# Three by-key score banks in turn, and by-key and by-query halves interleaved, in a fused attention tower

### Which function is being tuned?

```python
qkv = (x @ qkv_w + qkv_b).reshape(Bw, Nw, 3, nh, dh)
q, k, v = (qkv[:, :, 0], qkv[:, :, 1], qkv[:, :, 2])
attn = jnp.einsum('bnhd,bmhd->bhnm', q * scale, k)
bias = jnp.transpose(rpb_table[rel_idx], (2, 0, 1))
attn = jax.nn.softmax(attn + bias[None], axis=-1)
out = jnp.einsum('bhnm,bmhd->bnhd', attn, v).reshape(Bw, Nw, Cd)
return out @ proj_w + proj_b
```

### What does the change do?

The by-key halves take banks 4, 5 and 6 in turn over all halves of all heads, so that each half waits for the exponential three halves earlier, and each half waits for one of the two counters only. On TensorE the order within a tile becomes: by-key half 1 of s, by-query half 0 of s, `values`, by-query half 1 of s, by-key half 0 of s + 1 (in tile 2 of a head `values` comes behind all four). The wait for the row maximum of tile s - 2 now stands ahead of the by-query half 0, and the signal to VectorE is on half 1. As 64 halves of a group of four heads don't divide by 3, the loop's body holds three groups. GpSimd's split waits for the last row maximum last, no longer for two other counters behind it.

```diff
@@ -311,8 +311,8 @@
         S1A, S2A, PVB = 0, 4, 7
 
 
-        def key_bank(s, j):
-            return S2A + (2 if j else s % 2)
+        def key_bank(head, s, j):
+            return S2A + (NT * 2 * head + 2 * s + j) % 3
 
 
         Q_TERMS = (slice(0, 3), slice(3, 6, 2), slice(4, 5))
@@ -625,10 +625,10 @@
                 pool.sem_inc(corner_seen, 1)
                 gp.tensor_scalar(nmax[:, v, 0:1], nmax[:, v, 0:1], corner_max[:, v:v + 1], None, ALU.min
                                  ).then_inc(max_seq, 1)
+                pool.wait_ge(max_turned[v], g2 + 1)
+                pool.wait_ge(max_seq, k + 1)
                 pool.wait_ge(s1_reduced[0], g * (NT // 2) + NT // 2)
                 pool.wait_ge(s1_reduced[1], g * (NT // 2) + NT // 2)
-                pool.wait_ge(max_turned[v], g2 + 1)
-                pool.wait_ge(max_seq, k + 1)
 
                 def step(n, ins):
                     ins.then_inc(max_seq, 1)
@@ -789,7 +789,7 @@
                 act.wait_ge(o_stored[v % 2], it * 32 + 16 * (-1, 0, 0, 1)[u] + 1)
                 A.activation(o_t[:, v % 2, :], ps[:, PVB, 0:2 * P], ACT.Copy).then_inc(o_copied[v], 1)
 
-            def attend_act(it, first, last):
+            def attend_act(it, group, first, last):
                 for u in range(RING):
                     g = it * RING + u
                     for s in range(NT):
@@ -798,7 +798,7 @@
                             if j == 0:
 
                                 act.wait_ge(pv_done[s % 4], g * (NT // 4) + (s // 4 + 1))
-                            A.activation(probs[:, s % 4, HALF * j:HALF * (j + 1)], ps[:, key_bank(s, j), :],
+                            A.activation(probs[:, s % 4, HALF * j:HALF * (j + 1)], ps[:, key_bank(group * RING + u, s, j), :],
                                          ACT.Exp).then_inc(exp_done[j], 1)
                             if (s, j) == (2, 0) and not (first and u == 0):
                                 output_copy(it, g, u)
@@ -806,10 +806,11 @@
                             act.wait_ge(gap_ready, 1)
                             A.activation(e_gap[:, TILES[0]], gap[:, TILES[0]], ACT.Exp).then_inc(e_gap_ready, 1)
 
-            attend_act(0, True, False)
-            with act.Fori(1, G // RING - 1) as it:
-                attend_act(it, False, False)
-            attend_act(G // RING - 1, False, True)
+            attend_act(0, 0, True, False)
+            with act.Fori(1, G // RING - 1, 3) as it:
+                for n in range(3):
+                    attend_act(it + n, 1 + n, False, False)
+            attend_act(G // RING - 1, G // RING - 1, False, True)
             output_copy(G // RING, G, 0)
 
             def gelu(k):
@@ -1391,14 +1392,14 @@
                 return mm(ps[:, bank + j, :], q_ring[rows, u, P * s:P * (s + 1)],
                           k_ring[rows, u, HALF * j:HALF * (j + 1)], start=True, stop=True)
 
+            def scores_lower(g, s, u):
+
+                pe.wait_ge(s1_reduced[s % 2], g * (NT // 2) + s // 2)
+                scores_by_query(g, s, u, 0)
+
             def scores_upper(g, s, u):
 
-                pe.wait_ge(s1_reduced[s % 2], g * (NT // 2) + s // 2)
-                scores_by_query(g, s, u, 1)
-
-            def scores_lower(g, s, u):
-
-                scores_by_query(g, s, u, 0).then_inc(s1_ready, 1)
+                scores_by_query(g, s, u, 1).then_inc(s1_ready, 1)
 
             for at in range(2):
                 score(at)
@@ -1463,15 +1464,15 @@
             pe.wait_ge(v_pad_ready, B)
 
 
-            def scores_by_key(s, u, j):
+            def scores_by_key(head, s, u, j):
 
                 corner = s == NT - 1 and j == 0
                 rows = slice(UPPER * j, UPPER * j + MAXROWS)
-                last = mm(ps[:, key_bank(s, j), :], k_ring[rows, u, P * s:P * (s + 1)],
+                last = mm(ps[:, key_bank(head, s, j), :], k_ring[rows, u, P * s:P * (s + 1)],
                           q_ring[rows, u, HALF * j:HALF * (j + 1)], start=True, stop=not corner)
                 if corner:
                     for i in range(PARTS):
-                        last = mm(ps[:, key_bank(s, j), 0:P], x_ring[:, u, i, :], flip_b[:, :], start=False,
+                        last = mm(ps[:, key_bank(head, s, j), 0:P], x_ring[:, u, i, :], flip_b[:, :], start=False,
                                   stop=(i == PARTS - 1))
                 last.then_inc(s2_ready, 1)
 
@@ -1568,9 +1569,9 @@
                       (2, 4): [(project_attention, 2)], (2, 6): [(turn_norm, 0)], (2, 7): [(logits, 0)],
                       (3, 1): [(turn_logits, 0)], (3, 4): [(turn_norm, 1)]}
 
-            def attend_pe(it, first, last):
+            def attend_pe(it, group, first, last):
                 for u in range(RING):
-                    g = it * RING + u
+                    g, head = it * RING + u, group * RING + u
                     ahead = not (last and u >= RING - 2)
                     start, end = first and u == 0, last and u == RING - 1
                     v = (u + 1) % RING
@@ -1580,20 +1581,27 @@
                                    (it + (u + 2) // RING) * (16 * N_OPERANDS) + 16 * N_OPERANDS)
                     if start:
                         pe.wait_ge(max_rows[u][0], N_MAX_ROWS)
-                        scores_by_key(0, u, 0)
+                        scores_by_key(head, 0, u, 0)
                     for s in range(NT):
 
-                        if s == NT - 1 and not end:
-                            pe.wait_ge(max_rows[v % 2][0], it * (2 * N_MAX_ROWS) + ((u + 1) // 2 + 1) * N_MAX_ROWS)
                         if s == 0:
                             pe.wait_ge(max_rows[u % 2][1], it * (2 * N_MAX_ROWS) + (u // 2 + 1) * N_MAX_ROWS)
-                        for j in range(2):
-                            pe.wait_ge(exp_done[j], g * NT + (s + 1))
-                        scores_by_key(s, u, 1)
-                        if s + 1 < NT:
-                            scores_by_key(s + 1, u, 0)
-                        elif not end:
-                            scores_by_key(0, v, 0)
+                        pe.wait_ge(exp_done[0], g * NT + (s + 1))
+                        scores_by_key(head, s, u, 1)
+
+                        def next_by_key():
+                            pe.wait_ge(exp_done[1], g * NT + (s + 1))
+                            if s + 1 < NT:
+                                scores_by_key(head, s + 1, u, 0)
+                            elif not end:
+                                pe.wait_ge(max_rows[v % 2][0],
+                                           it * (2 * N_MAX_ROWS) + ((u + 1) // 2 + 1) * N_MAX_ROWS)
+                                scores_by_key(head + 1, 0, v, 0)
+
+                        if ahead:
+                            scores_lower(g + 2, s, (u + 2) % RING)
+                        else:
+                            next_by_key()
                         if s == 0 and not start:
                             values(it, g - 1, NT - 2, (u - 1) % RING)
                         if s == 1 and not start:
@@ -1602,16 +1610,17 @@
                             values(it, g, s - 2, u)
                         if ahead:
                             scores_upper(g + 2, s, (u + 2) % RING)
-                            scores_lower(g + 2, s, (u + 2) % RING)
+                            next_by_key()
                         if s == 2:
                             values(it, g, 0, u)
                         for stage, b in WITHIN.get((u, s), []) if last else []:
                             stage(b)
 
-            attend_pe(0, True, False)
-            with pe.Fori(1, G // RING - 1) as it:
-                attend_pe(it, False, False)
-            attend_pe(G // RING - 1, False, True)
+            attend_pe(0, 0, True, False)
+            with pe.Fori(1, G // RING - 1, 3) as it:
+                for n in range(3):
+                    attend_pe(it + n, 1 + n, False, False)
+            attend_pe(G // RING - 1, G // RING - 1, False, True)
             for m in (NT - 2, NT - 1):
                 values(G // RING - 1, G - 1, m, RING - 1)
 
```

### What does the profiler show before the change?

One profiled execution on the slowest core, in us unless ns is written; L12 is line 12 of the kernel. 1 busy time (PEld: TensorE's weight loads), 2 busy tenths in 40 slices (PEclk: granted clock), 3 DMA queues, 4 the chain that ended last, 5 costly groups with the idle time before them and its releaser, 6 DMA issues.

```text
span 541.4 us, 13018 instructions
## 1 busy us (share of the span) xinstructions
PE 508.7 (94%) x4152; PEld 170.5 (31%) x4156; DVE 448.7 (83%) x625; ACT 360.7 (67%) x643; POOL 101.1 (19%) x229
## 2 busy tenths in 40 slices
PE   7999898668999999999999999999998889999996
PEld 6233233221333333333333333333332332242221
DVE  2658687967999999999999999999999577787753
ACT  2011222456899998999999999999998576536442
POOL 9821013134010010100101011010110531211100
PEclk9999999965999999999999999999999899999999
DMA  7920269483233232332323223232243001000000
GB/s 248 269 74 2 54 209 253 128 242 118 58 92 82 69 88 77 88 82 68 88 72 90 80 73 83 72 92 79 75 135 93 22 12 44 12 19 2 19 21 19
DMA packets 53185, 47.39 MB, mean 88 GB/s; under 512 B 26298, under 2 KB 41123, under 8 KB 53155
## 3 DMA queue, kind: packets, MB, share of 16 engines
q1 hardware_dynamic: 53154, 47.00, 31.7%
HBM read 30.80 MB, written 16.70 MB: 88 GB/s over the span
## 4 chain that ended last, share of the span: by engine, by line
PE 77%; DVE 12%; issue 4%; ACT 2%; DMA 2%; POOL 1%; SPq 1%; DVEq 0%; POOLq 0%; ACTq 0%
PE ps L1485 23%; PE ps L1391 13%; PE ps L1470 11%; PE ps L1634 6%; PE ps L1660 6%; PE ps L1324 4%; PE ps L1313 4%; DVE nmax L927 4%; DVE gated L952 2%; PE ps L1474 1%; PE ps L1647 1%; DVE qk_rest L992 1%; ACT probs L801 1%; PE ps L1536 1%; PE ps L1293 1%
## 5 line engine op out<-in xcount | busy, mean ns | idle before, releaser
L801 ACT ACTIVATE probs<-ps 128x512 f32<-128x512 f32 x512 | 278.8, 598 | 36.5 <-PE ps L1470 24.3
L927 DVE TENSOR_REDUCE nmax<-ps 128x1 f32<-128x1024 f32 x210 | 241.7, 1214 | 8.2 <-PE ps L1391 7.6
L1485 PE MATMUL ps<-probs,v_ring 128*32 128x256 f32 x2048 | 165.3, 396 | 0.3 <-ACT o_t L790 0.3
L1470 PE MATMUL ps<-q_ring,k_ring 51*128 51x512 bf16 x512 | 102.4, 387 | 5.7 <-DMA q_ring<-maxima 3.7
L1391 PE MATMUL ps<-k_ring,q_ring 48*128 48x512 bf16 x480 | 95.5, 392 | 0.4
L1485 PEld LDWEIGHTS ps<-probs,v_ring 128*32 128x32 f32 x2048 | 40.7, 108 | 61.6 <-issue 32.7
L1223 DVE TENSOR_TENSOR probs<-probs,ps 128x1024 f32<-128x1024 f32 x32 | 39.0, 1220 | 20.0 <-PE ps L1647 13.6
L820 ACT ACTIVATE probs<-ps,wide_w 128x1024 f32<-128x1024 f32 x32 | 35.1, 1114 | 27.8 <-PE ps L1634 26.4
L1391 PEld LDWEIGHTS ps<-k_ring,q_ring 48*128 48x128 bf16 x480 | 23.2, 93 | 95.7 <-issue 64.4
L641 POOL TENSOR_TENSOR max_p<-nmax,zeros 128x8 bf16<-128x8 f32 x32 | 6.5, 202 | 249.3 <-DVE nmax L927 235.9
L952 DVE SCALAR_TENSOR_TENSOR gated<-ps,v_s,gamma_sb 128x1024 f32<-128x1024 f32 x32 | 40.7, 1281 | 14.1 <-PE ps L1313 13.6
(11 more groups left out here) (177 smaller groups left out, 404.3 us busy)
## 6 DMA issues: line engine op xcount, KB each, us to landing
k_ring<-qk_parts SPq DMA_DIRECT2D x64, 96.0 KB, 2.4
q_ring<-qk_parts SPq DMA_DIRECT2D x64, 96.0 KB, 2.4
gamma_sb<-gamma_t SPq DMA_DIRECT2D x4, 1024.0 KB, 10.6
v_padded<-v_pad SPq DMA_DIRECT2D x4, 1024.0 KB, 5.7
v_ring<-v_padded SPq DMA_DIRECT2D x32, 128.0 KB, 3.2
outputs<-o_t SPq DMA_DIRECT2D x32, 128.0 KB
qk_parts<-qk_h SPq DMA_DIRECT2D x8, 384.0 KB, 4.7
x_ring<-bias_parts SPq DMA_DIRECT2D x32, 96.0 KB, 3.0
```

What stands on the lines that cost most here:

```text
L801: A.activation(probs[:, s % 4, HALF * j:HALF * (j + 1)], ps[:, key_bank(s, j), :], ACT.Exp).then_inc(exp_done[j], 1)
L927: V.tensor_reduce(nmax[:, par, s:s + 1], scores, AX, ALU.max, negate=True).then_inc(s1_reduced[s % 2], 1)
L1470: last = mm(ps[:, key_bank(s, j), :], k_ring[rows, u, P * s:P * (s + 1)], q_ring[rows, u, HALF * j:HALF * (j + 1)], start=True, stop=not c ...
L1485: last = mm(ps[VC * j:VC * (j + 1), PVB, 0:2 * P], v_ring[:, u, m, :], probs[:, m % 4, 2 * P * j:2 * P * (j + 1)], start=(m == 0), stop=(m ...
```

### How long did it take before?

| | |
|---|---|
| median of 3 runs | 544.62 us (544.58 to 544.85) |
| profiled execution | 543.22 us, its span 541.4 us |
| PE busy | 508.7 us (94%) |
| DVE busy | 448.7 us (83%) |
| ACT busy | 360.7 us (67%) |
| POOL busy | 101.1 us (19%) |
| 512 exponentials, L801 | 278.8 us busy, 598 ns each |
| 210 row maxima, L927 | 241.7 us busy, 1214 ns each |
| granted TensorE clock, mean | 0.975 of full speed |

### What did the forecast say?

The prediction saw TensorE and VectorE almost without a gap in the attention and expected longer by-query latency to starve VectorE: about 28 heads x 0.6 to 0.7 us, less some overlap, adds 15 us, giving 560 us, between 542 and 571.

### Did it help?

Slower: a run takes 5.9% more time than it did.

The changed kernel takes 576.27 us (574.52 to 577.16, 4 runs) against 544.6 us before (542.55 to 544.85, 4 runs): a ratio of 1.0592, with a 95% interval of 1.0567 to 1.0617, so 5.9% slower. Its profiled span is 574.3 us, 32.9 us more.

The account below looks back on a forecast made before the run.

Parts of the forecast that it names:

- The latency: By-query scores in the attention: bank release to next maximum takes 0.06 + 0.32 + 0.57 + 0.39 = 1.34 us, before 0.45 us.
- the loop over two tiles: VectorE's row maxima: 1.34 us from release plus a maximum of about 1.2 us makes 2.54 us, where 2 x 1.14 = 2.28 did.
- The cost of a head: Attention head scored ahead: some three pairs of tiles lose 0.26 us each, 0.78 us in all, before GpSimd's return.
- 0.1 us a head for GpSimd: Transpose at a head's end: GpSimd's reordered waits return about 0.1 us of the 0.3 us lost there.
- an overlap that no row showed: Over the heads scored ahead: some unseen overlap lowers about 28 x 0.6 to 0.7 us to 15 us.
- Tile 2 escapes: Tile 2 of each attention head: no loss there, as no values matmuls stand between its by-query halves.
- strongest other side: Attention: early half 0 keeps VectorE fed, third bank frees ScalarE and TensorE; about 539 us; chance of any faster result 0.23.

### Why the direction was right and the size only half

**Main cause, as forecast.** The forecast was 560 us, 15 us more than before, between 542 and 571. The kernel got slower by 31.7 us (544.6 to 576.27), above all because the values matmuls now stand between the two by-query halves. The first half can start only when the maximum of tile s - 2 has freed its banks, and VectorE gets its signal only after the second. With the order of before put back and all else of the change kept, the kernel took 545.38 us; with the values matmuls moved behind all four halves and the halves still interleaved, 542.11 us; and with the new order alone on the old kernel, 577.87 us. VectorE's idle time ahead of its maxima rose from 8.2 to 28.9 us, ahead of tiles 3, 5 and 7 of each head.

**The latency was right.** The prediction put the way from a freed bank pair to the next maximum at 1.34 us and the loop over two tiles, that way and the maximum itself, at 2.54 us. The trace after shows 1.37 and 2.59 us.

**The cost of a head was the term that was mis-sized.** The prediction counted three pairs of tiles at 0.26 us of excess each over two maxima without a gap (2.28 us), 0.78 us in a head. Measured against the same kernel with the old order, a head lost 10.65 - 9.50 = 1.15 us, 31.1 us in 27 heads. The pairs up to tiles 5 and 7 take 2.59 and 2.62 us, an excess of 0.31 and 0.34 us; the pair up to tile 3 takes 2.69 to 2.85 us, an excess of 0.41 to 0.57; together 1.06 to 1.22 us. The term was short by 0.37 us a head, some 10 us in 27 heads, the largest miss. The prediction then took off 0.1 us a head for GpSimd and 2 to 5 us more for an overlap that no row showed, from 17 to 20 us down to 15. Nothing in the traces shows such an overlap: each pair's whole excess is in the head.

**"Tile 2 escapes" held for tile 2 alone.** It was argued that tile 2 has no values matmuls between its halves and so costs nothing. VectorE indeed doesn't wait ahead of it in the ordinary heads. But its values matmuls stand behind its halves and wait for ScalarE's copy of the output of the head before. That copy stands behind the exponential of half 0 of tile 2, whose by-key half now comes last in tile 1 instead of ahead of the values matmuls. TensorE waits 0.46 us for it in each head, ahead of tile 3. With the copy set ahead of that exponential the wait ahead of tile 3 fell from between 0.36 and 0.49 us to 0.24 us and the head to 10.50 us, some 4 us in 27 heads.

**The loop's stop was missing.** The prediction had no term for the loop of three groups and gave no reason for leaving it out. At the jump back ScalarE stood for 3.45 us and TensorE for 4.6 us, which then ran some 5 us at a granted clock of 0.50; the two heads around took 6.3 us more than ordinary ones. The kernel before with nothing but the longer loops took 5.7 us more, ratio 1.0105 (1.0054 to 1.0156). With one group in the loop the five heads at the jumps back took 9.72 to 9.87 us and their neighbours 9.58 to 9.66, so 0.1 to 0.3 us a jump at most. Without the 6.3 us the changed kernel would have come to about 570 us, an estimate that lies just inside the predicted 542 to 571; it took this miss and the one on the head's cost together to leave it. The kernels with the long loop moved 38 packets of instructions (0.62 MB) on queue 8, those with the short one 18 (0.29 MB); that the stop is a fetch of instructions is argued from this, not shown, and SyncE's issue of one transfer beside it also took 2.48 us (from 301.23 us) where its neighbours took 0.34 to 0.37. The Trainium skill's page "Runtime: NRT & Kernel Launch" says in "Instruction fetch mechanics" that instructions are fetched ahead only in sequence, in 16 KiB blocks, and that a jump to a target outside the two-block window stalls until it has been fetched; the packets of about 16 KB (0.62 MB / 38) and the place of the gap agree with it.

**The side effects had the right sign.** GpSimd's reordered waits cut VectorE's wait from 0.31 to 0.16 us, but only in about every second head, which is 1.0 us less for 27 heads; in the whole time it can't be told (ratio 0.9989, 0.9938 to 1.004). The prediction's strongest other side was that the third bank with its split waits frees ScalarE and TensorE and takes the kernel to 539 us. Banks, waits and GpSimd's order together do gain: with the old order in place a head takes 9.50 instead of 9.64 us, 3.8 us in 27 heads. Under the new order they gain more, 10.65 against 10.95 us. VectorE starves all the same, so this side lost.

**The balance**, over the 27 heads between the same two maxima, with the order counted last: - 3.8 us for banks, waits and GpSimd's order, + 31.1 us for the order, + 6.3 us for the stop, 33.6 us (with the order counted first it is + 35.4 and - 8.1); the two traces differ there by 293.79 - 260.25 = 33.5 us. The parts outside give back 0.6 us, and the spans differ by 32.9 us.

### What carries over to other kernels?

Where two bank pairs feed an engine that is always busy, price a new order on the producer by the whole loop: release, everything that stands between the first and the last matmul of the tile, the result, and the consumer's own time, against two of the consumer's periods. Once that loop is longer, count its full excess for every turn, as it was paid here; take nothing off it for an overlap that no row shows. Keep the halves of one tile together, let unrelated work stand before or behind them, look at what else waits for a matmul that has moved, and give a longer loop body a cost of its own.

### What was unexpected of the hardware?

A loop body of three groups instead of one brought a stop at its one jump back of 2.19 to 3.45 us on ScalarE, which with TensorE's wait and its time at half clock cost 4.9 to 7.9 us over two heads in the traces of five kernels, while the five jumps back of the short body cost 0.1 to 0.3 us each at most. Where TensorE ran at a granted clock of 0.50 for some 4 us (values behind all four halves) the two heads lost 4.9 us, where it did so for some 10 us (the old order put back) 7.9 us. With one by-key and one by-query half side by side on different rows of the array, four halves took 0.56 us, no more than four in the pairs of before (0.58 us from the first by-query half at 270.61 to the values matmuls at 271.19), so which two halves stand side by side did not matter to TensorE.
